# First attention of a decoder: five banks for scores, two banks for turned tiles, heads turned a round earlier, late queries in rounds 0 and 1

**Profiler page.** The page is one execution under the profiler, slowest core; times in us unless marked ns, Lnnn a source line. Parts: engine busy times, 40 slices in busy tenths (PEclk is TensorE's granted clock), DMA queues, the critical chain, the costliest instruction groups (busy, mean ns, idle before and its releaser), DMA issues.

```text
span 2941.6 us, 36427 instructions
## 1 busy us (share of the span) xinstructions
PE 2462.7 (84%) x12808; PEld 1366.7 (46%) x12808; DVE 1714.4 (58%) x3148; ACT 1168.8 (40%) x2694; POOL 719.4 (24%) x1001
## 2 busy tenths in 40 slices
PE   4989999968778999885978899988686889999755
PEld 2555544534355554453435554444343555445432
DVE  3564643467766462557766556165786655525688
ACT  5552312237565221215655331212574533121275
POOL 0002131035500232013630123102461021310255
PEclk9999999978999999996989999998798999999877
DMA  6011010020020110001020021002002010100000
GB/s 237 1 44 51 21 40 1 1 72 1 30 78 18 49 46 15 1 31 41 8 99 2 23 64 26 14 1 72 0 8 99 16 49 23 40 1 1 0 1 29
DMA packets 58841, 99.36 MB, mean 34 GB/s; under 512 B 13220, under 2 KB 13604, under 8 KB 58152
## 3 DMA queue, kind: packets, MB, share of 16 engines
q1 hardware_dynamic: 58664, 97.03, 9.9%
HBM read 88.63 MB, written 8.39 MB: 33 GB/s over the span
## 4 chain that ended last, share of the span: by engine, by line
PE 61%; DVE 19%; ACT 11%; issue 6%; POOL 2%; DVEq 0%; ACTq 0%; POOLq 0%
PE psum L463 18%; PE psum L457 17%; ACT prob L872 4%; PE psum L529 3%; DVE f_am L1343 3%; PE psum L545 2%; DVE f_a L1089 2%; PE psum L595 2%; DVE bn L1032 2%; DVE neg_max L1082 1%; ACT xT L848 1%; PE psum L761 1%; DVE f_g L1331 1%; PE psum L558 1%; PE psum L822 1%
## 5 line engine op out<-in xcount | busy, mean ns | idle before, releaser
L457 PE MATMUL psum<-xT,weights 128*128 128x512 f32 x1152 | 521.6, 606 | 8.7 <-ACT xT L848 6.0
L457 PEld LDWEIGHTS psum<-xT,weights 128*128 128x128 f32 x1152 | 219.1, 195 | 266.3 <-issue 257.4
L463 PE MATMUL psum<-weights,mixed 128*128 128x512 f32 x768 | 338.4, 596 | 5.3 <-DVE mixed L1287 3.1
L872 ACT ACTIVATE prob<-psum,neg_max 128x128 f32<-128x128 f32 (+3 forms) x512 | 263.8, 526 | 193.1 <-DVE neg_max L1082 193.1
L463 PE MATMUL psum<-weights,xT 128*128 128x512 f32 x640 | 289.1, 596 | 2.6 <-DVE recip L1244 1.6
L1082 DVE TENSOR_REDUCE neg_max<-psum 128x1 f32<-128x128 f32 (+3 forms) x512 | 217.2, 481 | 106.5 <-PE psum L534 55.3
L1386 POOL TENSOR_SCALAR var<-stats 128x1 f32<-128x1 f32 x192 | 65.0, 338 | 796.1 <-DVE stats L1033 796.1
L1395 POOL TENSOR_TENSOR f_a<-f_a,f_z 128x256 f32<-128x256 f32 x256 | 191.8, 753 | 246.1 <-DVE f_a L1089 241.9
L463 PEld LDWEIGHTS psum<-weights,mixed 128*128 128x128 f32 x768 | 143.5, 191 | 183.1 <-issue 169.4
L987 ACT ACTIVATE f_a<-f_g,conv_b,conv_w 128x256 f32<-128x256 f32 x256 | 151.9, 593 | 172.9 <-DVE f_g L1331 172.7
L1104 DVE COPY turned<-psum 128x512 f32<-128x512 f32 x240 | 161.6, 681 | 89.3 <-PE psum L545 88.4
(11 more groups left out here) (242 smaller groups left out, 4043.5 us busy)
## 6 DMA issues: line engine op xcount, KB each, us to landing
mixed<-in_x SPq DMA_DIRECT2D x8, 1024.0 KB, 8.1
x<-in_x SPq DMA_DIRECT2D x8, 1024.0 KB, 8.1
out<-x SPq DMA_DIRECT2D x16, 512.0 KB, 2.8
w1f<-in_w SPq DMA_DIRECT2D x4, 1024.0 KB, 7.8
w2f<-in_w SPq DMA_DIRECT2D x4, 1024.0 KB, 15.3
weights<-in_a_k SPq DMA_DIRECT2D x4, 1024.0 KB, 10.9
weights<-in_a_q SPq DMA_DIRECT2D x4, 1024.0 KB, 12.9
weights<-in_a_v SPq DMA_DIRECT2D x4, 1024.0 KB, 14.6
```

The source lines that it names most:

```text
L457: last = mm(bank[:, 0:n], weights[weight][:, c, heads(g)], rhs(c), start=(c == 0), stop=(c == C - 1))
L463: last = mm(bank, lhsT(c), weights[weight][:, c, :], start=(c == 0), stop=(stop and c == C - 1))
L872: last = run(sb["prob"][:, slot, o:o + keys], bank[:, o:o + keys], ACT.Exp, bias=sb["neg_max"][:, n, qc, j:j + 1], accum_out=sb["a_sum"][: ...
```

**Timings so far.**

- time, median of 3 runs: 2948.23 us (2943.43 to 2949.97)
- profiled execution: time, span: 2943.58 us, 2941.6 us
- busy PE / PEld / DVE / ACT / POOL: 2462.7 / 1366.7 / 1714.4 / 1168.8 / 719.4 us
- mean granted clock of TensorE: 0.922 of full speed
- windows around the first attention (60 to 225, 785 to 955, 1500 to 1665, 2215 to 2371 us): busy PE: 142.68, 130.14, 128.81, 120.91 us
- the same, busy DVE: 89.43, 110.64, 108.37, 104.08 us
- the same, busy ACT: 86.82, 91.61, 91.08, 87.77 us
- the same, granted clock: 0.97, 0.95, 0.91, 0.93

**Reference program.**

```python
for start in range(0, S, W):            # W = 512, S = 1024
    end = min(start + W, S)
    wq = q[:, :, start:end, :]
    wk = k[:, :, :end, :]
    wv = v[:, :, :end, :]
    scores = jnp.einsum('bhqd,bhkd->bhqk', wq, wk) * scale
    mask = jnp.triu(jnp.ones((ws, end), dtype=bool), k=1)
    scores = jnp.where(mask[None, None], neg, scores)
    attn = jax.nn.softmax(scores, axis=-1)
    outs.append(jnp.einsum('bhqk,bhkd->bhqd', attn, wv))
...
x = _layernorm(x + _L0_attn_ref(x, Wq, Wk, Wv, Wo))      # stage a
x = _layernorm(x + _L0_xattn_ref(x, ctx, ...))           # stage b
x = _layernorm(x + _L0_ffn_ref(x, ...))                  # stage c
x = _layernorm(x + _L1_attn_ref(x, ...))                 # stage d
x = _layernorm(x + _L1_xattn_ref(x, ctx, ctx))           # stage e
x = _layernorm(x + _L1_ffn_ref(x, ...))                  # stage f
```

**Change tried.** The scores of all four heads take their banks from one ring of five (banks 0, 1, 2, 5, 7), which the late queries and `a_rows` use as well. Turned tiles have one bank for heads 0 and 2 (bank 3, copied out by VectorE) and one for heads 1 and 3 (bank 4, copied out by ScalarE; before, ScalarE copied head 3 alone). Heads 0 and 1 of round i are turned at the end of round i, ahead of the scores of round i + 1, and heads 2 and 3 behind those scores. VectorE takes the maxima of all four heads in one go; ScalarE does the exponential of head 0 first, then copies head 3 of the round before, then does the exponentials of heads 1 to 3. The late queries (4 to 7) are made in rounds 0 and 1 of every batch, into a buffer of their own, and in batch 0 the twelve first projections are all made ahead of the first scores.

```diff
--- before.py
+++ after.py
@@ -75,6 +75,9 @@
     return max(ATTENDS.index((i, k)) for k in range(len(GROUPS[i]))) + 1
 
 
+FIRST_PROJECTIONS = [("a_key", 0), ("a_query", 0), ("a_value", 0), ("a_key", 1), ("a_value", 1), ("a_query", 2),
+                     ("a_value", 2), ("a_query", 1), ("a_value", 3), ("a_key", 2), ("a_query", 3), ("a_key", 3)]
+
 HALVES = [(w, t, half) for w in range(W) for t in range(WT) for half in range(2)]
 HALF_LAG = 2
 HALF_SLOTS = 4
@@ -128,41 +131,38 @@
 
 def schedule(b):
 
-    first = b == 0
     steps = [("a_begin",), ("weight", 3)]
-    if first:
-        steps += [("a_key", 0), ("a_query", 0), ("a_value", 0)]
+    if b == 0:
+        steps += FIRST_PROJECTIONS
     for i in range(len(GROUPS) + 2):
         g, k = divmod(i, 5)
+        of_two_ago = {0: [("a_attend", i - 2, 0), ("a_attend", i - 2, 1)], 1: [("a_attend", i - 2, 0)],
+                      2: [("a_rows", 2 * g), ("a_attend", i - 2, 0)],
+                      3: [("a_attend", i - 3, 1), ("a_attend", i - 2, 0), ("a_attend", i - 2, 1)],
+                      4: [("a_rows", 2 * g - 1), ("a_attend", i - 2, 0)]}
         if i < len(GROUPS):
             steps.append(("a_score", i))
         if 1 <= i <= len(GROUPS):
-            steps += [("a_turn", i - 1, j) for j in (0, 1, 3)]
-        before = i - 2
-        if k == 4 and before >= 0:
-            steps.append(("a_rows", 2 * g))
-        if k == 1 and before >= 0:
-            steps.append(("a_rows", 2 * g - 1))
+            steps += [("a_turn", i - 1, 2), ("a_turn", i - 1, 3)]
+        if i < W:
+            steps += [("a_query", W * C // 2 + 2 * i), ("a_query", W * C // 2 + 2 * i + 1)]
         if i >= 2:
-            steps += {0: [("a_attend", before, 0), ("a_attend", before, 1)], 1: [("a_attend", before, 0)],
-                      2: [("a_attend", before, 0), ("a_divide", 2 * (before // 5))],
-                      3: [("a_attend", before - 1, 1), ("a_attend", before, 0), ("a_attend", before, 1)],
-                      4: [("a_attend", before, 0), ("a_divide", 2 * (before // 5) + 1)]}[before % 5]
-        if first:
-            steps += {0: [("a_query", 1)], 1: [("a_value", 1), ("a_value", 2)], 2: [("a_value", 3)]}.get(i, [])
-        if g < C - 1 and (first or g > 0):
-            steps += {0: [("a_key", g + 1)] if first else [], 2: [("a_query", 2 * g + 2)], 3: [("a_query", 2 * g + 3)]}.get(k, [])
-        if 1 <= i <= len(GROUPS):
-            steps.append(("a_turn", i - 1, 2))
+            steps += of_two_ago[(i - 2) % 5]
         if k == 3 and g < C:
             steps.append(("a_recip", 2 * g))
         if k == 0 and i > 0:
             steps.append(("a_recip", 2 * g - 1))
+        if i < len(GROUPS):
+            steps += [("a_turn", i, 0), ("a_turn", i, 1)]
+        if k == 4:
+            steps.append(("a_divide", 2 * g))
+        if k == 1 and i >= 2:
+            steps.append(("a_divide", 2 * g - 1))
         if i == 12:
             steps += [("weight", 4), ("weight", 6)]
         if i == 18:
             steps.append(("weight", 5))
-    steps += [("a_out", 0, 0), ("a_out", 0, 1), ("b_load",), ("a_out", 1, 0), ("transpose", 1, 0), ("transpose", 1, 1), ("a_out", 1, 1),
+    steps += [("a_end",), ("a_out", 0, 0), ("a_out", 0, 1), ("b_load",), ("a_out", 1, 0), ("transpose", 1, 0), ("transpose", 1, 1), ("a_out", 1, 1),
               ("transpose", 1, 2), ("transpose", 1, 3), ("b_context",), ("weight", 7), ("weight", 8), ("weight", 9)]
     steps += [("b_query", 0, g) for g in range(C)]
     steps += [("transpose", 1, t) for t in range(WT, T)]
@@ -210,8 +210,7 @@
     if b < B - 1:
         for t in range(T):
             at.setdefault(6 + 3 * t, []).append(("ahead", t))
-        for i, step in enumerate((("a_key", 0), ("a_query", 0), ("a_value", 0), ("a_key", 1), ("a_value", 1), ("a_query", 2),
-                                  ("a_value", 2), ("a_query", 1), ("a_value", 3), ("a_key", 2), ("a_query", 3), ("a_key", 3))):
+        for i, step in enumerate(FIRST_PROJECTIONS):
             at.setdefault(24 + 10 * i // 3, []).append(("next", step))
     for n, step in ((1, ("e_turn", 1)), (1, ("e_out", 1, 0)), (3, ("e_out", 1, 1)), (5, ("f_round", 1)), (7, ("f_turn", 1))):
         at.setdefault(n, []).append(step)
@@ -357,9 +356,9 @@
     now = [0]
     act_ring = Ring(nc, now, banks[0:3], q["act_ring_filled"], q["act_ring_freed"])
     dve_ring = Ring(nc, now, banks[3:6], q["dve_ring_filled"], q["dve_ring_freed"])
-    last_ring = Ring(nc, now, banks[7:8], q["last_ring_filled"], q["last_ring_freed"])
-    turn_ring = Ring(nc, now, banks[3:5], q["turn_ring_filled"], q["turn_ring_freed"])
-    turn_act_ring = Ring(nc, now, banks[5:6], q["turn_act_ring_filled"], q["turn_act_ring_freed"])
+    a_ring = Ring(nc, now, [banks[i] for i in (0, 1, 2, 5, 7)], q["a_ring_filled"], q["a_ring_freed"])
+    turn_ring = Ring(nc, now, banks[3:4], q["turn_ring_filled"], q["turn_ring_freed"])
+    turn_act_ring = Ring(nc, now, banks[4:5], q["turn_act_ring_filled"], q["turn_act_ring_freed"])
     b_heads = (banks[6], banks[7])
     x, xT, ident, ones = sb["x"], sb["xT"], sb["ident"], sb["ones"]
     x_next = sb["mixed"][:].rearrange("p w c n -> p (w c) n")
@@ -377,7 +376,7 @@
         return now[0] * PER[name] + n
 
     def ring_of(name):
-        for ring in (dve_ring, turn_ring, turn_act_ring, last_ring):
+        for ring in (dve_ring, turn_ring, turn_act_ring, a_ring):
             if ring.holds(name):
                 return ring
         return act_ring
@@ -403,11 +402,14 @@
         slot = f"weight_loaded{i % SLOTS}"
         eng.wait_ge(q[slot], 16 * at(slot, i // SLOTS + 1))
 
-    def score_ring(j):
-        return act_ring if j < 3 else last_ring
-
     def turned_ring(j):
-        return turn_ring if j < 3 else turn_act_ring
+        return turn_act_ring if j % 2 else turn_ring
+
+    def query(n):
+        return sb["a_q"][:, n, :] if n < Q_SLOTS else sb["a_q_late"][:, n - Q_SLOTS, :]
+
+    def query_ring(n):
+        return act_ring if n < Q_SLOTS else a_ring
 
     def a_turned(eng, i, j):
 
@@ -482,6 +484,9 @@
                     if now[0] > 0:
                         pe.wait_ge(q["f_out_taken"], at("f_out_taken", 0))
                     dve_ring.drained(pe)
+                elif kind == "a_end":
+                    for ring in (a_ring, turn_ring, turn_act_ring):
+                        ring.drained(pe)
                 elif kind == "transpose":
                     stage, t = arg
                     normed(pe, stage - 1, t + 1)
@@ -512,21 +517,23 @@
                     g, w = divmod(n, W)
                     weight_ready(pe, "a_q")
                     xT_ready(pe, 0, WT * w + WT - 1)
-                    project(act_ring.claim(pe, step), "a_q", g, lambda c: xT[:, c, tokens(w)], D)\
-                        .then_inc(act_ring.filled, 1)
+                    project(query_ring(n).claim(pe, step), "a_q", g, lambda c: xT[:, c, tokens(w)], D)\
+                        .then_inc(query_ring(n).filled, 1)
                 elif kind == "a_score":
 
                     i, = arg
                     segs = GROUPS[i]
+                    if i == 0:
+                        act_ring.drained(pe)
                     taken(pe, ("a_key", segs[0][0] // W))
                     for n, _, _ in segs:
                         taken(pe, ("a_query", n))
-                    scores = [score_ring(j).claim(pe, ("a_score", i, j)) for j in range(G)]
+                    scores = [a_ring.claim(pe, ("a_score", i, j)) for j in range(G)]
                     for k, (n, qc, o) in enumerate(segs):
                         keys = P * (qc + 1)
                         for j in range(G):
                             r = slice(HD * j, HD * j + HD)
-                            mm(scores[j][:, o:o + keys], sb["a_q"][r, n % Q_SLOTS, heads(qc)],
+                            mm(scores[j][:, o:o + keys], query(n)[r, heads(qc)],
                                sb["a_k"][r, n // W, 0:keys], start=(k == 0), stop=False)
                     ends = [o + P * qc for _, qc, o in segs]
                     for j, bank in enumerate(scores):
@@ -536,7 +543,7 @@
                             a, z = ends
                             blocks_of = bank.rearrange("p (i k) -> p i k", k=P)[:, a // P:z // P + 1:(z - a) // P, :]
                             last = mm(blocks_of, sb["ident16"][:], mask_q[:, None, :].broadcast_to([P, 2, P]), start=False, stop=True)
-                        last.then_inc(score_ring(j).filled, 1)
+                        last.then_inc(a_ring.filled, 1)
                 elif kind == "a_turn":
                     i, j = arg
                     taken(pe, ("a_score", i, j))
@@ -563,10 +570,10 @@
 
                     n, = arg
                     pe.wait_ge(q["a_spread"], at("a_spread", n + 1))
-                    bank = act_ring.claim(pe, step)
+                    bank = a_ring.claim(pe, step)
                     for qc in range(WT):
```

(53 more changed lines are left out.)

**Outcome.** New time over old: 0.9711, so faster.

| | before | after |
|---|---|---|
| time, median | 2947.4 us (4 runs, 2943.43 to 2949.97) | 2862.14 us (4 runs, 2859.34 to 2864.12) |
| ratio after to before | | 0.9711 (95%: 0.9694 to 0.9728) |
| span of the profiled execution | 2941.6 us | 2861.4 us |
| busy PE / DVE / ACT | 2462.7 / 1714.4 / 1168.8 us | 2421.0 / 1669.5 / 1199.7 us |
| mean granted clock | 0.922 | 0.933 |

A forecast was written before the change was run, and what follows sets the result against it. No engine was taken as full where the change acts; rounds wait for the previous exponentials to free banks. Batches 1 to 3 give -36 us, batch 0 +3, sum -33: 2915 us, range 2898 to 2934.

The forecast's parts named there:

- the tail behind the last scores: First attention, after round 19's scores: the forecast's sum has no separate term for this stretch.
- The scores wait for the exponentials to free their banks.: Last batch's first attention, before the change: rounds without a projection wait at their start; rounds 7 to 19 take 86.90 us.
- The new cycle is four maxima, one copy, a handover and two heads turned, 6.05 or 5.75 us, mean 5.9.: Changed attention rounds: about 6.05 us, about 5.75 with one 512-wide row of scores; TensorE's own work, near 4.7, stays below.
- Rounds 2 to 18 save 18 us a batch: First attention, called rounds 2 to 19: 17 x 5.9 = 100 us against 119 before, 18 less.
- The late queries give back about 6 us.: First two rounds: queries add 14.8 us; the 6.9 us wait and round 1's idle hide part, about 6 comes back.
- Net 12 us in batches 1 to 3.: First attention of batches 1 to 3: 12 us gained in each after the queries' cost, -36 in the sum.
- Batch 0 is about 3 us worse.: Batch 0: nine projections move ahead of all scores, 33 us with nothing beside them; about 3 us worse.
- Strongest way to the other side: the single turned bank becomes a ping-pong, 2965 us.: Turn and copy on the even bank: rounds 6.9 us, 4 us lost a batch, 2965 us; chance of slower 0.07.

**Why the prediction was too small: the rounds were right, the tails and batch 0 were not.**

The forecast was 2915 us with a range of 2898 to 2934; the kernel takes 2862.14 us, against 2947.4 before (ratio 0.9711, 0.9694 to 0.9728). It had counted 33 us of gain where the two profiled spans differ by 80.2. Of the 47 us that it missed, 33 lie in two of its terms: the tail behind the last scores, which it put at nothing, and batch 0, which it put at 3 us worse.

**The main cause.** The fifth bank for the scores, with the late queries in rounds 0 and 1 that it makes cheap. Before, four score banks meant that the scores of a round waited for ScalarE, for the last exponentials of the round before or for the copy of the reciprocals behind them; a round took 6.27 to 6.6 us (up to 7.2 at a lower clock), or 8.59 with a query. With bank 5 alone taken out of the changed kernel's ring it took 2938.72 us instead of 2862.14: rounds went from 5.88 us (two rows of scores) and 5.56 (one row) to 6.65 and 6.04 us, with the exponentials in the chain, and in batch 3 the first late query had to wait 4.14 us for a bank.

The runs make a ladder from the kernel before to the changed one. The last column is the first attention of all four batches in the traces, with the time ahead of batch 0's first scores:

| kernel | median | attention |
|---|---|---|
| before | 2947.4 us | 688.3 us |
| copies of turned heads split evenly, batch 0's twelve projections first | 2929.49 us | 675.9 us |
| and the division behind the turned heads, heads 0 and 1 turned ahead | 2911.66 us | 662.8 us |
| and the fifth score bank | 2878.35 us | 619.7 us |
| and the late queries in rounds 0 and 1 (the changed kernel) | 2862.14 us | 610.5 us |

So the bank brings 33 us of the time and 43 of the 78 us that the attention lost. With the queries already early it is worth 77 (73 in the attention); the bank and the queries together bring 50. The two columns differ because the other stages, which do the same work, took 2246 to 2257 us from kernel to kernel, by and large the longer the more of it TensorE spent at half the clock (377 to 398 us).

**What else.** Dividing behind the turning of heads 0 and 1 brings 13 us (2875.35 us with the division put ahead of it again; 11 us by the ratios to before), mostly in the tail. Turning two heads ahead of the next scores brings nothing that can be measured (2864.68 us without it). A kernel with four banks, late queries in their old rounds, the division first and nothing turned ahead, so with only the copies of turned heads split evenly between VectorE and ScalarE and batch 0's projections first, took 2929.49 us: about 20 us of the gain belong there, by its ratio of 0.9930. The traces show 12 of them in the attention: 14 less in batches 1 to 3, 9 of these in the tail, and 2 more in batch 0. The even split was not run apart from ScalarE's new order and from batch 0's order. The clock has a part in all of this: over the attention of the four batches the granted clock was 0.97, 0.95, 0.92 and 0.94 before and 1.00 after, and no run holds it fixed.

**Step by step.**

- *The scores wait for the exponentials to free their banks.* Right, and shown by taking bank 5 out.
- *The new cycle is four maxima, one copy, a handover and two heads turned, 6.05 or 5.75 us, mean 5.9.* Right in its parts: the chain shows these pieces, 5.88 and 5.56 us, mean 5.77. (The forecast's own pieces add up to 6.10 us, not 6.05.) In the timeline the maxima start 1.40 us after the scores, as said; from there to the copy it is 2.66 us instead of 2.84, from the copy to the turn 0.83 instead of 0.88, and the two heads take 0.99 (0.98 forecast). The forecast gave the need to turn two heads before the next scores as the price of turning ahead, but with the heads turned behind the scores the rounds were the same 5.88 us: the cycle of maxima, copy and turn closes either way.
- *Rounds 2 to 18 save 18 us a batch (called rounds 2 to 19 in the forecast).* Right in kind, a little small: measured 20.6, 22.4 and 20.8 in batches 1 to 3. Part of the rest is the clock: before, rounds 5, 10 and 15 of batch 2 took 7.2 us each where round 5 of batch 3 took 6.3, with matmuls at a lower granted clock (0.76 over round 5 of batch 2); after, no round does.
- *The late queries give back about 6 us.* Measured 5.2 (15.1 to 20.3 us for rounds 0 and 1).
- *Net 12 us in batches 1 to 3.* This step failed. It ended the account at round 19's scores and gave the tail behind them, up to the first matmul of the output projection, nothing; the tail went from 15.8, 16.4 and 15.5 us to 10.2. That is 17 us in three batches, 4 more in batch 0.
- *Batch 0 is about 3 us worse.* This failed in its sign: 12.6 us better. The nine projections ahead of the scores did cost what was said (31.3 us against 33). Against them stands what the rounds were rid of: before, rounds 2 to 18 of batch 0 took 135.0 us, as two of its projection rounds took 10.6 us and one 12.0 rather than 8.6; after, they take 98.1 like every other batch. Moving the projections did not turn the sign by itself: with that and the even split alone, batch 0 reached its output projection 1.9 us later than before. The later division with heads 0 and 1 turned ahead then brought 3.5 us, the fifth bank 10.4 and the early queries 0.7. The forecast gives no working for its 3 us, and its rows are all of batch 3, so whether it left these gains out or misjudged the projections stays open.
- *Strongest way to the other side: the single turned bank becomes a ping-pong, 2965 us.* TensorE does wait for the copy in every round from 2 on, 20.8 us in batch 3, but that wait lies inside the cycle of maxima, copy and turn that the forecast had added up.

The distance from 33 to the spans' 80.2 us is then: the tail of batches 1 to 3, 17.1; batch 0, 15.6; rounds 2 to 18 of batches 1 to 3, 9.8 (63.8 against 54); rounds 0 and 1, 2.3 (15.7 given back against 18); outside the attention 2.4.

**The tail**, before, in batch 3. The division waits 1.36 us for ScalarE, TensorE then waits 2.03 us for a copy behind it, and at the end 1.69 us for the spread of the last reciprocals; the products with the values run at a lower clock, 0.59 over their 2.4 us (columns: start us, us, engine, line, operation, idle before and releaser):

```profile
2376.85 0.69 DVE L1116 TENSOR_TENSOR mixed<-psum,recip 128x512 f32<-128x512 f32 x1 [1.36 <-ACT recip L884]
...
2378.29 1.06 PE L545 MATMUL psum<-ident,prob 128*128 128x128 f32 x8 [2.03 <-DVE turned L1104]
...
2379.28 2.39 PE L558 MATMUL psum<-turned,a_v 128*32 128x128 f32 x48
...
2384.41 0.66 PE L568 MATMUL psum<-ident,a_spread 128*128 128x128 f32 x4 [1.69 <-POOL a_spread L1416]
```

After: the copy comes first, TensorE waits 0.51 us, the same 48 products take 1.52 us instead of 2.39:

```profile
2302.36 0.69 DVE L1115 COPY turned<-psum 128x512 f32<-128x512 f32 x1 [0.88 <-PE psum L552]
...
2302.99 0.69 DVE L1125 TENSOR_TENSOR mixed<-psum,recip 128x512 f32<-128x512 f32 x1
...
2303.20 1.06 PE L552 MATMUL psum<-ident,prob 128*128 128x128 f32 x8 [0.51 <-DVE turned L1115]
...
2304.19 1.52 PE L565 MATMUL psum<-turned,a_v 128*32 128x128 f32 x48
```

Of the 17.1 us that the three tails lost, 9.1 came with the even split and ScalarE's new order (12.85 us a tail instead of 15.5 to 16.4), and 8.0 with the later division and heads 0 and 1 turned ahead (10.18 us).

The Trainium skill, in "Perfetto Trace Analysis", section "Optimization Strategy", says that the same gap repeating on the engine that should be saturated can mean that there isn't enough SBUF or PSUM for the next tile. The trace agrees: the wait for ACT at the start of the scores came back round after round before the change (16.0 us for exponentials and 9.1 for copies of reciprocals in batch 3's rounds), and it is gone with the fifth bank.

**What to carry to other kernels.**

When a buffer's release sets a pace, compute the two cycles apart, the one that goes over the release and the one that goes over the work itself; a buffer more is worth their difference (6.65 to 5.88 us a round here), and once it was there, reordering that only shifted the second cycle by half a turn was worth nothing. Filler work that claims the same buffers paid only with one to spare: the same early queries cost 27 us with four banks and brought 16 with five (20 and 9 us of attention). When several edits are told apart by whole times, look also at the stage itself: here the untouched stages moved by up to 11 us from kernel to kernel, with the clock. And close the account at the next stage's first instruction, with every batch's own rows: the tails and the batch with other contents held 33 of the 47 us that the forecast missed.

**What the runs showed of the hardware.**

Before the change TensorE stood idle for 6.88 us ahead of the scores of round 1 in batch 3. The granted clock was 0.62 over that round and 0.50 over its first 2.1 us, the lower of its two levels (1.2 GHz; the rows give the clock as a share of the higher, 2.4 GHz), and the same eight matmuls that took 1.14 us elsewhere took 2.09:

```profile
2245.03 2.09 PE L529 MATMUL psum<-a_k,a_q 32*128 32x512 f32 x8 [6.88 <-ACT prob L872]
```

After, two queries fill that gap and the scores take 1.14 us:

```profile
2184.45 3.67 PE L459 MATMUL psum<-xT,weights 128*128 128x512 f32 x8 [0.71 <-ACT prob L848]
...
2188.92 1.14 PE L536 MATMUL psum<-a_k,a_q 32*128 32x512 f32 x8
```

So the filler also bought back slow matmuls: the four queries are 14.8 us of TensorE by the row of before, and rounds 0 and 1 grew by 5.2. With the queries back in their old rounds the idle time and the slow stretch were there again (0.76 over rounds 0 and 1).

The Trainium skill, in "TensorE: Matmul & The Clock Gate", section "A second HAM failure mode: psum-queue depth-cycling", tells of a kernel that cycles through PSUM banks with short idle times between groups of matmuls, where the clock swings between its two levels. The trace of the kernel before agrees (clock 0.75 in round 15 of batch 3; its waits on the copy of the reciprocals are up to 1.7 us long). The changed kernel waits 19 times in batch 3, up to 1.3 us, and keeps 1.00; what told the two apart is not settled by these runs.
